# Where the routed rows of block one are added up: one-hot products on TensorE, or scatters into tables in memory

## The chip, the cores and the metric

One core of a Trainium2 chip runs the whole program in one launch. The metric is device time in microseconds (us): the median of three runs of the kernel before is 1165.6 us (1164.15 to 1166.62). One more execution was taken by the hardware profiler; every row below comes from it. Engines: PE is TensorE (PEld its weight loads), DVE VectorE, ACT ScalarE, POOL GpSimd, SP the engine that issues the plain DMAs.

## The reference, cut to what matters

Two transformer blocks work on 8 images of 16 x 16 tokens with 192 channels (2048 tokens). Block one is neighbourhood attention and then a mixture of experts: 32 experts, each token goes to 6 of them, an expert takes at most 48 tokens. Block two is a window-attention layer, then a causal attention with RMS norms and a second mixture of experts (16 experts, 2 per token). The change is at the end of block one's mixture:

```python
xb = x[token_buf].reshape(E, CAP, H)            # E = 32 experts, CAP = 48 slots each
gu = jnp.einsum('ech,ehf->ecf', xb, W_gate_up)
g, u = jnp.split(gu, 2, axis=-1)
yb = jnp.einsum('eci,eih->ech', jax.nn.silu(g) * u, W_down)
yb = yb * w_buf.reshape(E, CAP, 1)
routed = jnp.zeros((T, H), x.dtype).at[token_buf].add(yb.reshape(E * CAP, H))
return (routed + shared).reshape(B, S, H)
```

Every slot of every expert yields one weighted row of 192 numbers, and `routed` adds up to six such rows for each token. Empty slots have weight zero and token 0.

## The kernel before, in words

Four stages follow one another on the core; the engines' programs are written out by hand, each in its own order, and meet at semaphores.

**Stage A (to about 405 us)**, image by image: neighbourhood attention, router, shared expert. DVE stores each image's normalised rows (`a_row`), SP writes them to memory (`rows0`) and, on the same queue behind them, fills an eighth of block two's table `sorted_x` from a constant tile `empty` (4128 KB per image, L964). After the last image SP goes on to the weights of experts 4 and up (L966 to L978). POOL only takes roots here.

**Stage B (405 to 507 us)**: 16 pairs of experts lie in the two halves of the 128 partitions (64 slots each); `b_body(jj)` handles pairs 2jj and 2jj+1, so it runs eight times, and one run is called a step here. POOL first gathers the token rows of all pairs by 16 indirect DMAs (L1073). PE: gate and up products (L2006, L2011), transposes (L2025), down products (L2036) into bank M1. DVE: gate times up (L1473), then the product with the slot's weight from M1 (`y_f`, L1479), and the split of that product into three bf16 parts in `y0_all` (L1485 to L1488). PE's next down products wait for `b_yc`, which follows L1479 at once. Expert weights (1392 KB and 768 KB per pair) come through a ring of five slots; SP loads a slot again when PE has read it (`b_gu`, `b_y`).

**Combination.** A token's routed sum is a product with a one-hot matrix: POOL writes `comb_s` (16 instructions per half image, L1095: which slot belongs to which token, from `ids_rel`, which it lowers by 128 after each half image), and PE multiplies it with the three parts, 96 matmuls for an image (`c_comb`, L2056). Images 0 and 1 are combined between stages B and C. Images 2 to 7 are combined inside stage C.

**Stage C (507 to about 960 us)** runs `c_window(i)` and `c_causal(i)` for i = -1 to 7. `c_window(i)` holds window attention of image i+1 on PE, ACT and DVE, the rotation of image i's queries and keys on DVE (L1549 to L1558), and the combination of image i+2: on PE in pieces between the attention's units (the dictionary `extra`, L2119 to L2151), on DVE `combine(i+2)` (L1503: add the bank to the residual `x_all`, then the mean and variance, `w_var`) and `w_norm(i+2)` (L914). `c_causal(i)` is causal attention and the head of image i+2's window attention. POOL's order is a root, a half of the one-hot matrix, roots, the four scatters of `c_scatter` (L1107), the other half. Before the loop, DVE does `combine(0)`, normalisation, bias, split, `combine(1)`.

**Stage F** is block two's mixture over sorted rows; its scatters (L1144) and loads are not touched, but its semaphores are renamed.

Of the kernel before, what the change touches and what calls it, by code (L numbers as in the profile page):

```python
# [23 lines left out]
P = 128  # L24
B, IMG, C = 8, 16, 192
# [7 lines left out]
NPAIR = E0 // 2  # L33
DC0 = 4
# [12 lines left out]
WRING = 6  # L47
# [139 lines left out]
LINKS = {"A": 32, "B": 5}  # L187
# [17 lines left out]
def build(nc, d, out):  # L205
    ctx = ExitStack()
    with ctx:
# [92 lines left out]
        y0_all = y0_words.bitcast(BF16).rearrange("p (j s c) -> p j s c", j=NPAIR, s=3)  # L300
# [9 lines left out]
        def pair_w(j0, j1):  # L310
# [27 lines left out]
        ids_rel = sb("ids_rel", [P, NPAIR])  # L338
        scratch = sb("scratch", [P, 32])
# [22 lines left out]
        comb_s = [w.bitcast(BF16).rearrange("p (t j k) -> p t j k", t=2, j=NPAIR)  # L362
                  for w in (hT_words, R[:, at:at + SC * 2 * P])]
# [48 lines left out]
        sorted_x = nc.dram_tensor("sorted_x", [(NBLOCK + 4) * P, ROW1], F32)  # L412
        token_y = nc.dram_tensor("token_y", [2 * TOK + 2 * P, C], F32)
# [34 lines left out]
        for n in ("cf_loaded", "cb_loaded", "x0_loaded", "x1_loaded", "x_loaded", "wqkv_loaded", "wproj_loaded", "router_loaded",  # L448
# [4 lines left out]
                  "b_idf", "b_weights", "b_link", "b_done",  # L453
                  "c_onehot", "c_comb", "c_link", "c_var", "c_u", "c_ss", "c_rstd", "c_xn", "c_xT", "c_xTc",
                  "c_mr", "a_tT", "a_tTc", "b_xT", "b_xTc", "b_y", "b_yc", "f_xT", "f_xTc", "f_y", "f_yc", "f_gu", "f_silu", "f_h", "f_link", "f_stored0", "f_stored1",
                  "c_logits", "c_negmax", "c_expl", "c_pool", "c_masks", "c_rank", "c_ranked", "c_slots", "c_done", "w_var", "w_rstd", "w_xn", "w_xT", "w_xTc", "c_raw", "m_xT", "m_xTc",
                  "e_link", "e_tiles", "scattered0", "scattered1", "zeroed", "f_place", "f_go", "e_empty", "g_link", "g_out", "stored",
                  "back0", "back1", "back2", "back3"):
            s(n)
        for j in range(NPAIR // 2):  # L460
            s(f"b_rows{j}")
        for j in range(WSLOTS):
            s(f"weights{j}")
# [465 lines left out]
        def _(sp):  # L929
# [28 lines left out]
            sp.wait_ge(s("set"), 1)  # L958
# [50 lines left out]
            def rows_ahead(t, j):  # L1009
                load_rows(t + WRING, j, lambda: (sp.wait_ge(s("f_xT"), t + 1), sp.wait_ge(s("f_place"), t + 1)))  # L1010
# [33 lines left out]
        def _(pool):  # L1044
# [25 lines left out]
            pool.wait_ge(s("b_idf"), 1)  # L1070
# [21 lines left out]
            def c_onehot(i, t):  # L1092

                for j in range(NPAIR):
                    ins = nc.gpsimd.tensor_scalar(comb_s[i % 2][:, t, j, :], cst("iota_tok"), ids_rel[:, j:j + 1], None,  # L1095
                                                  ALU.is_equal)
                ins.then_inc(s("c_onehot"), 1)
                pool.wait_ge(s("c_onehot"), 2 * i + t + 1)
                link(nc.gpsimd.tensor_tensor(ids_rel[:, :], ids_rel[:, :], cst("back").to_broadcast([P, NPAIR]),
                                             ALU.add))  # L1100
# [9 lines left out]
            for t in range(2):  # L1110
                c_onehot(0, t)
            pool.wait_ge(s("b_y"), 6)
            for t in range(2):
                c_onehot(1, t)
# [3 lines left out]
            for i in range(-1, B):  # L1118
                if i >= 1:
                    c_root("h", i - 1)  # L1120
                if i >= 0 and i + 3 < B:
                    c_onehot(i + 3, 0)
                if 0 <= i < B - 2:
                    w_root(i + 2)
                if i < 0:
                    c_onehot(i + 3, 0)
                if i < 0:
                    c_onehot(i + 3, 1)
# [5 lines left out]
                if 0 <= i < B - 3:  # L1134
                    c_onehot(i + 3, 1)
# [172 lines left out]
        def _(dve):  # L1308
# [33 lines left out]
            nc.vector.memset(empty, 0.0).then_inc(s("e_empty"), 1)  # L1342
            dve.wait_ge(s("e_empty"), 1)
# [8 lines left out]
            dve.wait_ge(s("set"), 1)  # L1352
# [99 lines left out]
            nc.vector.tensor_copy(ids_rel[:, :], ids_f[:, :])  # L1452
            nc.vector.tensor_copy(ids_i[:, :], ids_f[:, :]).then_inc(s("b_idf"), 1)
# [14 lines left out]
            def b_body(jj, more):  # L1468
                link = Links(dve, s("b_done"), jj, LINKS["B"])
                for r in range(2):  # L1470
# [11 lines left out]
                def part(k):  # L1482
                    return y0_all[:, bass.ds(2 * jj, 2), k, :]
                nc.vector.memset(scratch[:, 14:15], 0.0).then_inc(s("b_yc"), 1)
# [866 lines left out]
```

## Time and profile before

| | |
|---|---|
| median of three runs | 1165.6 us (1164.15 to 1166.62) |
| the profiled execution | 1164.46 us, of which the span of the trace is 1162.5 us |
| busy over the span | PE 990.2 us (85%), DVE 689.5 (59%), ACT 525.4 (45%), POOL 319.5 (27%) |
| mean granted TensorE clock | 0.962 of full speed |
| DMA | 144.04 MB, mean 124 GB/s; in slices of 29 us between 412 and 416 GB/s at most |

The span is what the trace covers; 1.96 us of the profiled execution lie around it. Matmuls are pipelined, so PE's busy share says little by itself: what ends last in a stage is read from the chain of waits, and what an engine waited for from the number in brackets behind its row. The granted clock is 1.00 at 2.4 GHz and 0.50 at 1.2 GHz.

### The profile page before, as it was taken

Reading aid. Unit: us, or ns where it says so; the run is one execution under the profiler, and the core shown is the slowest. Engines: PE = TensorE matmul, PEld = TensorE weight load, DVE = VectorE, ACT = ScalarE, POOL = GpSimd, SP = SyncE. Lnnn points to the kernel's source line nnn. Section 1 sums busy time; section 2 is a strip of 40 time slices with the busy share of each in tenths; the row PEclk is TensorE's granted clock in tenths of the full one; section 3 lists DMA queues with packets and bytes.
Section 4 is the critical chain, followed back from the end, with each engine's and each line's share of the span. In section 5 each row is a group of like instructions: output and inputs, shape, how many; then the busy total and the mean of one; then the engine's idle time right before and its main releaser. Section 6 shows DMA issues by size and latency. Waiting matters only on the chain.

```text
span 1162.5 us, 25677 instructions
## 1 busy us (share of the span) xinstructions
PE 990.2 (85%) x9376; PEld 780.5 (67%) x9398; DVE 689.5 (59%) x2181; ACT 525.4 (45%) x1287; POOL 319.5 (27%) x514
## 2 busy tenths in 40 slices
PE   4799999999999879987879888889887769999991
PEld 2576776767767535565757676767766548989991
DVE  5686776866867423436466777776776564423334
ACT  0553634525436212204566767666667654222220
POOL 0000000000000083346544446474420221423331
PEclk9999999999999889998989999999998988999996
DMA  9150541513505499920000000000000029799935
GB/s 340 48 155 1 154 113 40 153 52 102 153 0 153 134 302 416 412 56 1 2 1 2 1 1 20 1 20 15 6 20 1 21 89 371 268 388 311 313 139 180
DMA packets 68852, 144.04 MB, mean 124 GB/s; under 512 B 4864, under 2 KB 55184, under 8 KB 66592
## 3 DMA queue, kind: packets, MB, share of 16 engines
q1 hardware_dynamic: 64208, 132.23, 33.9%
q0 software_dynamic: 4560, 10.69, 2.7%
q8 instruction: 53, 0.87, 0.3%
q14 instruction: 31, 0.25, 0.1%
HBM read 96.69 MB, written 46.20 MB: 123 GB/s over the span
## 4 chain that ended last, share of the span: by engine, by line
PE 48%; issue 17%; DVE 17%; ACT 8%; DMA 5%; POOL 4%; POOLq 0%; DVEq 0%; ACTq 0%; SPq 0%
PE bank L1919 8%; PE bank L644 5%; PE bank L667 4%; PE bank L2056 4%; DMA R<-in_ffn_gu 4%; DVE neg_max L745 3%; PE bank L709 3%; PE bank L598 3%; ACT R L774 3%; PE bank L1947 2%; PE bank L621 2%; PE bank L851 2%; ACT R L783 2%; PE bank L844 2%; DVE R L914 1%
## 5 line engine op out<-in xcount | busy, mean ns | idle before, releaser
L774 ACT ACTIVATE R<-bank,neg_max 128x128 f32<-128x128 f32 (+2 forms) x576 | 189.1, 401 | 85.4 <-DVE neg_max L745 84.0
L1095 POOL TENSOR_SCALAR R<-cf,ids_rel 128x128 bf16<-128x128 f32 x256 | 166.1, 667 | 39.4 <-PE bank L2036 38.8
L745 DVE TENSOR_REDUCE neg_max<-bank 128x2 f32<-128x352 f32 (+2 forms) x216 | 130.1, 610 | 57.9 <-PE bank L621 53.2
L644 PE MATMUL bank<-cf,R 128*128 128x128 f32 x864 | 136.5, 282 | 19.4 <-ACT R L783 14.8
L1047 POOL TENSOR_TENSOR rstd<-mean_var,cf 128x2 f32<-128x2 f32 x24 | 4.7, 196 | 447.0 <-DVE mean_var L909 447.0
L644 PEld LDWEIGHTS bank<-cf,R 128*128 128x128 f32 x864 | 98.0, 144 | 41.4 <-ACT R L774 22.1
L783 ACT ACTIVATE R<-bank 128x512 f32<-128x512 f32 (+1 forms) x216 | 102.6, 507 | 26.8 <-PE bank L644 26.8
L1919 PE MATMUL bank<-R 64*116 64x256 f32 (+1 forms) x512 | 97.7, 399 | 0.0
L797 ACT ACTIVATE R<-bank 128x1024 bf16<-128x1024 bf16 x72 | 71.2, 1021 | 53.9 <-PE bank L598 53.0
L598 PE MATMUL bank<-cb,R 128*128 128x128 bf16 x1008 | 71.1, 231 | 15.3 <-DVE R L575 15.3
L1919 PEld LDWEIGHTS bank<-R 64*116 64x116 f32 (+1 forms) x512 | 65.2, 180 | 26.4 <-issue 16.7
L621 PE MATMUL bank<-R 128*128 128x128 bf16 (+2 forms) x576 | 77.6, 238 | 6.0 <-ACT R L797 1.8
L1285 ACT ACTIVATE R<-bank 128x384 f32<-128x384 f32 x47 | 23.1, 491 | 125.4 <-PE bank L2239 125.4
L598 PEld LDWEIGHTS bank<-cb,R 128*128 128x128 bf16 x1008 | 64.8, 104 | 20.8 <-issue 10.2
L2056 PE MATMUL bank<-R 128*128 128x192 bf16 x768 | 70.9, 246 | 3.6 <-DVE R L1488 2.6
L2232 PE MATMUL bank<-xsT,R 128*128 128x128 f32 x564 | 69.1, 280 | 0.5 <-ACT xsT L1280 0.5
L2232 PEld LDWEIGHTS bank<-xsT,R 128*128 128x128 f32 x564 | 68.0, 197 | 0.9 <-ACT xsT L1280 0.9
L2056 PEld LDWEIGHTS bank<-R 128*128 128x128 bf16 x768 | 63.9, 98 | 4.5 <-DVE R L1488 3.0
L667 PE MATMUL bank<-R 128*32 128x128 f32 x1152 | 50.6, 283 | 14.9 <-ACT R L783 13.4
L621 PEld LDWEIGHTS bank<-R 128*128 128x128 bf16 x576 | 45.7, 99 | 25.4 <-issue 10.3
L1853 DVE TENSOR_TENSOR place_i<-places,cf 128x1 int32<-128x1 f32 x47 | 7.4, 159 | 89.6 <-DMA token_y<-y_f,place_i 89.6
L2248 PE MATMUL bank<-R 128*128 128x192 f32 x282 | 52.5, 337 | 6.4 <-DVE y_f L1856 6.4
(257 smaller groups left out, 1842.6 us busy)
## 6 DMA issues: line engine op xcount, KB each, us to landing
R<-in_ffn_w SPq DMA_DIRECT2D x48, 864.0 KB, 7.3
sorted_x<-cmp SPq DMA_DIRECT2D x8, 4128.0 KB, 17.2
R<-in_ffn_gu SPq DMA_DIRECT2D x16, 1392.0 KB, 21.3
R<-in_ffn_dn SPq DMA_DIRECT2D x16, 768.0 KB, 18.5
xs_words<-sorted_x SPq DMA_DIRECT2D x47, 129.0 KB, 5.4
R<-token_y SPq DMA_DIRECT2D x8, 384.0 KB, 6.1
rows<-R SPq DMA_DIRECT2D x8, 224.0 KB, 2.3
out_x<-x_all SPq DMA_DIRECT2D x16, 96.0 KB, 2.4
```

Source lines behind the costliest of these rows:

```text
L598: ins = nc.tensor.transpose(bank[:, :].bitcast(BF16)[:, (h * 2 + t) * P:(h * 2 + t + 1) * P], qk_parts[:, row, :, :].rearrange("p s e -> p ...
L621: ins = nc.tensor.matmul(bank[:, g * kw:(g + 1) * kw], q_ap(h, t), k_ap(a, h, k0, kw), start=not mask, stop=not mask or g == len(heads) - 1)
L644: ins = nc.tensor.transpose(PT[u % 2][:, at + g * P:at + (g + 1) * P], probs[:, u % 3, g * kw + c0:g * kw + c0 + P], ident)
L667: ins = nc.tensor.matmul(OB[t][j * HV:(j + 1) * HV, col:col + P], v_ap(a, h, vt), probsT[:, u % 4, at + g * P:at + (g + 1) * P], start=(k ...
L745: nc.vector.tensor_reduce(neg_max[:, u % 4, 0:g], score_bank(a, u)[:, 0:g * kw].rearrange("p (g k) -> p g k", g=g), AX, ALU.max, negate=Tr ...
L774: ins = nc.scalar.activation(probs[:, u % 3, g * kw:(g + 1) * kw], score_bank(a, u)[:, g * kw:(g + 1) * kw], ACT.Exp, bias=neg_max[:, u % ...
L783: copies_pt(lambda dst, src: nc.scalar.activation(dst, src, ACT.Copy), a, v).then_inc(psem("pta"), 1)
L797: nc.scalar.activation(qkT[:, h0:h0 + heads, :].rearrange("p h t -> p (h t)"), bank[:, :].bitcast(BF16)[:, 0:heads * 256], ACT.Copy, scale ...
L1095: ins = nc.gpsimd.tensor_scalar(comb_s[i % 2][:, t, j, :], cst("iota_tok"), ids_rel[:, j:j + 1], None, ALU.is_equal)
L1919: ins = nc.tensor.matmul(GATE[g % 3][part][0:DP0, c * 256:(c + 1) * 256], wsgu[rows, 2 if k else part, at:at + DP0], xnT_all[rows, k, :], ...
L2056: ins = nc.tensor.matmul(bank[:, t * C:(t + 1) * C], comb_s[i % 2][:, t, j, :], y0_all[:, j, k, :], start=(j == 0 and k == 0), stop=(j == ...
L2232: nc.tensor.matmul(GU[r][part][:, c * P:(c + 1) * P], w[:, part * FF + c * P:part * FF + (c + 1) * P], xsT[:, r, 0, :], start=(c == 0), st ...
```

## The change: what it does

The 96 matmuls per image, the one-hot matrices and the three-way split are gone. There are four new tables in memory, `routed_x[0..3]`, with a row of 192 floats for each token and 128 spare rows. SP fills them with zeros in stage A, behind the fill of `sorted_x`: four DMAs of 192 KB for each image. In step jj DVE writes the weighted product straight from the bank into one of two buffers `y0`, and POOL issues four indirect DMAs that add rows to memory (`compute_op=ALU.add`), 64 rows each: half of the partitions of one of the two pairs goes to one table. Each table gets a chain of eight such scatters; a link waits until the one before it on that table has landed (`routed{k}`). DVE's write of step jj waits for the four scatters of step jj-2. Empty slots go to the spare rows. When all 32 scatters have landed, SP reads the tables back, four loads of 192 KB for an image, two images deep. Images 0 and 1 are added up on DVE (four additions each); for images 2 to 7 POOL adds the four parts (three instructions, `c_sum`) and DVE adds the sum.

```diff
 # SP, stage A
             sp.dma_start(sx[NBLOCK - 1], empty).then_inc(s("zeroed"), 16)
+            for k in range(NACC):
+                sp.dma_start(routed_x[k][TOK:TOK + P, :], empty[:, 0:C]).then_inc(s("routed_zeroed"), 16)
             with sp.Fori(0, B) as i:
...
+                for k in range(NACC):
+                    sp.dma_start(routed_t[k][bass.ds(i, 1)].rearrange("a p t c -> (a p) t c"),
+                                 empty[:, 0:C].unsqueeze(1).to_broadcast([P, 2, C])).then_inc(s("routed_zeroed"), 16)
 # SP, behind the last weights of stage B
+            for k in range(NACC):
+                sp.wait_ge(s(f"routed{k}"), 16 * (NPAIR // 2))
+            for m in range(B):
+                if m >= 2:
+                    sp.wait_ge(s("w_var"), m - 1)
+                for k in range(NACC):
+                    sp.dma_start(routed[:, m % 2, k, :, :], routed_t[k][m]).then_inc(s(f"routed_loaded{m % 2}"), 16)
 # POOL, behind the gathers
+            pool.wait_ge(s("routed_zeroed"), 16 * NACC * (B + 1))
+            pool.wait_ge(s("b_link"), 6)
+            for jj in range(NPAIR // 2):
+                pool.wait_ge(s("b_yc"), jj + 2)
+                for k in range(NACC):
+                    r, h = divmod(k, 2)
+                    if jj:
+                        pool.wait_ge(s(f"routed{k}"), 16 * jj)
+                    pool.indirect_dma_start(out=routed_x[k][:, :],
+                                            out_offset=bass.IndirectOffsetOnAxis(ids_to[half(0), h, 2 * jj + r:2 * jj + r + 1], 0),
+                                            in_=y0[half(h), jj % 2, r, :], in_offset=None,
+                                            compute_op=ALU.add).then_inc(s(f"routed{k}"), 16)
 # POOL, stage C: c_onehot and its calls go, c_sum(i + 2) stands ahead of w_root(i + 2)
+            def c_sum(m):
+                pool.wait_ge(s(f"routed_loaded{m % 2}"), 16 * NACC * (m // 2 + 1))
+                if m >= 4:
+                    pool.wait_ge(s("w_var"), m - 1)
+                part = routed[:, m % 2]
+                for k in range(2):
+                    ins = nc.gpsimd.tensor_tensor(part[:, 2 * k, :, :], part[:, 2 * k, :, :], part[:, 2 * k + 1, :, :], ALU.add)
+                    link.inc(ins)
+                pool.wait_ge(s("c_pool"), link.base + link.k)
+                nc.gpsimd.tensor_tensor(routed_sum[:, m % 2, :, :], part[:, 0, :, :], part[:, 2, :, :], ALU.add)\
+                    .then_inc(s("c_sum"), 1)
 # DVE, stage B
                 dve.wait_ge(s("b_y"), jj + 1)
-                link(nc.vector.tensor_tensor(y_f[:, :, :], two(M1[:, 0:2 * C]),
-                                             wsl[:, bass.ds(2 * jj, 2)].unsqueeze(2).to_broadcast([P, 2, C]), ALU.mult))
...
-                link(nc.vector.tensor_copy(part(0), y_f[:, :, :]))
-                link(nc.vector.tensor_tensor(y_f[:, :, :], y_f[:, :, :], part(0), ALU.subtract))
-                link(nc.vector.tensor_copy(part(1), y_f[:, :, :]))
-                link(nc.vector.tensor_tensor(part(2), y_f[:, :, :], part(1), ALU.subtract))
+                if jj >= 2:
+                    for k in range(NACC):
+                        dve.wait_ge(s(f"routed{k}"), 16 * (jj - 1))
+                nc.vector.tensor_tensor(y0[:, jj % 2, :, :], two(M1[:, 0:2 * C]),
+                                        wsl[:, bass.ds(2 * jj, 2)].unsqueeze(2).to_broadcast([P, 2, C]), ALU.mult)\
+                    .then_inc(s("b_yc"), 1)
 # DVE, stage C
             def combine(m):
-                dve.wait_ge(s("c_comb"), 2 * m + 2)
-                link(nc.vector.tensor_tensor(image_x(m), image_x(m), two((T1 if m == 1 else M1)[:, 0:2 * C]), ALU.add))
+                if m < 2:
+                    dve.wait_ge(s(f"routed_loaded{m % 2}"), 16 * NACC)
+                    for k in range(NACC):
+                        link(nc.vector.tensor_tensor(image_x(m), image_x(m), routed[:, m, k, :, :], ALU.add))
+                else:
+                    dve.wait_ge(s("c_sum"), m - 1)
+                    link(nc.vector.tensor_tensor(image_x(m), image_x(m), routed_sum[:, m % 2, :, :], ALU.add))
                 ln_stats(link, m, s("w_var"), mean_var_w)
 # PE: c_comb and all its calls go
-            c_comb(0, 0, 2 * NPAIR)
-            c_comb(1, 0, NPAIR, T1)
             w_head(0)
-            c_comb(1, NPAIR, NPAIR + 4, T1)
```

The rest of the diff: DVE works out the target rows (`ids_to`, four small instructions behind `ids_i`) instead of `ids_rel`'s copy; the waits on `b_done`, `b_idf`, `e_empty` and `f_link` are folded into other semaphores (`b_link`, `set`, `f_place`).

## Rows read from the trace of the kernel before

**Rows 1.** The page, part 4: the chain that ended last, by line.
```profile
PE bank L1919 8%; PE bank L644 5%; PE bank L667 4%; PE bank L2056 4%; DMA R<-in_ffn_gu 4%; DVE neg_max L745 3%; PE bank L709 3%; PE bank L598 3%; ACT R L774 3%; PE bank L1947 2%; PE bank L621 2%; PE bank L851 2%; ACT R L783 2%; PE bank L844 2%; DVE R L914 1%
```
**Rows 2.** Stretches of stage B: us; PE, PEld, DVE, ACT, POOL busy; clock; DMA; GB/s.
```profile
395.00:411.00 16.00, 13.92 (x111) 10.82 (x109) 7.07 (x13) 3.28 (x5) 4.59 (x5) 1.00 1.10 287
411.00:440.60 29.60, 23.27 (x159) 11.27 (x161) 8.07 (x18) 6.45 (x10) 25.91 (x38) 0.83 0.99 321
440.60:490.00 49.40, 47.81 (x380) 25.18 (x376) 21.12 (x46) 9.79 (x18) 10.50 (x17) 1.00 1.01 422
```
**Rows 3.** The chain in order of time, 476 to 532 us: start, us, what.
```profile
476.75 22.82 DMA R<-in_ffn_gu
...
507.11 0.56 DVE y_f L1479
...
509.70 12.05 PE bank L2056 x144
...
523.19 2.61 PE bank L844 x8
...
531.64 0.55 DVE x_all L1506
```
**Rows 4.** Engines by stretch, stage C: windows of images 1, 2, 4, 6 and 7.
```profile
558.54:590.95 32.41, 25.12 (x273) 21.39 (x274) 18.00 (x60) 16.08 (x43) 12.42 (x23) 0.95 0.00 1
617.41:642.67 25.26, 21.94 (x256) 18.59 (x254) 16.02 (x52) 15.60 (x42) 13.16 (x21) 1.00 0.01 2
...
721.67:747.48 25.81, 21.95 (x256) 18.60 (x254) 18.13 (x60) 15.60 (x42) 12.33 (x21) 1.00 0.01 2
...
826.42:851.47 25.05, 21.95 (x256) 18.60 (x254) 16.55 (x60) 15.59 (x42) 1.82 (x4) 1.00 0.01 2
878.73:900.88 22.15, 16.36 (x159) 11.98 (x157) 15.14 (x54) 15.52 (x43) 0.91 (x2) 0.85 0.00 1
```
**Rows 5.** DMA queues (packets, MB, share of 16 engines), 411 to 440.6 us; gathers (L1073).
```profile
q1 hardware_dynamic: 959, 7.63, 73.1%
q0 software_dynamic: 768, 1.84, 25.3%
...
DMA to landing us min/median/max: 8.5/12.4/16.9
```
**Rows 6.** Scatters L1107, stage C (landing, first and fourth); their queue, 985 to 1140 us.
```profile
DMA to landing us min/median/max: 2.4/2.7/3.2
...
704.05 1.10 POOL L1107 DMA_INDIRECT sorted_x<-m_rows,slots  x1 [0.17 <-issue]
...
708.12 1.23 POOL L1107 DMA_INDIRECT sorted_x<-m_rows,slots  x1 [0.30 <-issue]
...
q0 software_dynamic: 2309, 4.88, 8.6%
```
**Rows 7.** SP in order of time, end of the run; landing from the page's part 6.
```profile
1144.02 6.22 SPq L1036 DMA_DIRECT2D R<-token_y  x8
...
rows<-R SPq DMA_DIRECT2D x8, 224.0 KB, 2.3
```
**Rows 8.** DVE in order of time: image 0's addition; w_norm of image 5; window of image 7.
```profile
517.93 0.55 DVE L1506 TENSOR_TENSOR x_all<-x_all,bank 128x384 f32<-128x384 f32 x1 [8.29 <-PE bank L2056]
...
743.46 0.67 DVE L914 TENSOR_SCALAR R<-x_all,mean_var_w,rstd_w 128x192 f32<-128x192 f32 x2
...
896.45 0.23 DVE L735 RECIPROCAL rden<-bank 128x12 f32<-128x12 f32 x1 [1.74 <-PE bank L675]
```
**Rows 9.** PE and DVE in order of time, window of image 1.
```profile
570.59 0.61 PE L825 MATMUL bank<-cf,R 128*96 128x128 f32 x4
...
565.73 0.74 DVE L1527 SCALAR_TENSOR_TENSOR R<-R,rstd,norm_w 128x192 f32<-128x192 f32 x2
```
**Rows 10.** Two stretches of stage C in the columns of rows 2.
```profile
532.20:538.90 6.70, 4.86 (x46) 4.86 (x47) 3.81 (x14) 2.42 (x3) 5.61 (x10) 0.50 0.01 2
...
887.20:893.90 6.70, 5.07 (x42) 3.24 (x43) 5.15 (x15) 5.76 (x19) 0.00 (x0) 0.50 0.01 2
```

More of the change, by code:

```diff
@@ L33 @@
 NPAIR = E0 // 2
+NACC = 4
 DC0 = 4
@@ L186 @@
 A_FIRST, A_TAIL = 7, 3
-LINKS = {"A": 32, "B": 5}
+LINKS = {"A": 32}
 C_ORDER = [("ln", 0), ("u", 0)]
@@ L412, in build @@
         sorted_x = nc.dram_tensor("sorted_x", [(NBLOCK + 4) * P, ROW1], F32)
+        routed_x = [nc.dram_tensor(f"routed_x{k}", [TOK + P, C], F32) for k in range(NACC)]
+        routed_t = [w[0:TOK, :].rearrange("(i t p) c -> i p t c", t=2, p=P) for w in routed_x]
         token_y = nc.dram_tensor("token_y", [2 * TOK + 2 * P, C], F32)
@@ L1090, in c_root @@
                     root(link, meansq[:, :], EPS6).then_inc(s("c_rstd"), 1)
[L1092 to L1100, printed above, removed]
+            def c_sum(m):
[9 more added lines that the diff above has]
+                    .then_inc(s("c_sum"), 1)
             def c_scatter(m):
@@ L1109, in c_scatter @@
                                                 in_=m_row(m)[:, t, :], in_offset=None).then_inc(s(f"scattered{m % 2}"), 16)
[L1110 to L1114, printed above, removed]
             w_root(0)
@@ L1120, in _ @@
                     c_root("h", i - 1)
-                if i >= 0 and i + 3 < B:
-                    c_onehot(i + 3, 0)
                 if 0 <= i < B - 2:
+                    c_sum(i + 2)
                     w_root(i + 2)
[L1125 to L1128, printed above, removed]
                 if i + 1 < B:
@@ L1451, in _ @@
             dve.wait_ge(s("b_link"), 2)
-            nc.vector.tensor_copy(ids_rel[:, :], ids_f[:, :])
-            nc.vector.tensor_copy(ids_i[:, :], ids_f[:, :]).then_inc(s("b_idf"), 1)
+            nc.vector.tensor_copy(ids_i[:, :], ids_f[:, :]).then_inc(s("b_link"), 1)
+            nc.vector.tensor_scalar(ids_rel[:, :], ids_acc[:, :, 2], -1.0, 1.0, ALU.mult, ALU.add).then_inc(s("b_link"), 1)
+            dve.wait_ge(s("b_link"), 4)
+            nc.vector.scalar_tensor_tensor(ids_to[:, 0, :], ids_rel[:, :], cst("place")[:, NT:NT + 1], ids_f[:, :],
+                                           ALU.mult, ALU.add).then_inc(s("b_link"), 1)
+            dve.wait_ge(s("b_link"), 5)
+            nc.vector.tensor_copy(ids_to[half(0), 1, :], ids_to[half(1), 0, :]).then_inc(s("b_link"), 1)
             dve.wait_ge(s("a_shared"), B)
@@ L1503, in combine @@
             def combine(m):
-                dve.wait_ge(s("c_comb"), 2 * m + 2)
-                link(nc.vector.tensor_tensor(image_x(m), image_x(m), two((T1 if m == 1 else M1)[:, 0:2 * C]), ALU.add))
+                if m < 2:
+                    dve.wait_ge(s(f"routed_loaded{m % 2}"), 16 * NACC)
+                    for k in range(NACC):
+                        link(nc.vector.tensor_tensor(image_x(m), image_x(m), routed[:, m, k, :, :], ALU.add))
+                else:
+                    dve.wait_ge(s("c_sum"), m - 1)
+                    link(nc.vector.tensor_tensor(image_x(m), image_x(m), routed_sum[:, m % 2, :, :], ALU.add))
                 ln_stats(link, m, s("w_var"), mean_var_w)
@@ L2044, in _ @@
                 b_body(jj, jj + 1 < NPAIR // 2)
-            pe.wait_ge(s("b_done"), LINKS["B"] * (NPAIR // 2))
             pe.wait_ge(s("wc_loaded"), 16 * 3)
             pe.wait_ge(s("wf_loaded"), 16 * 4)
-            def c_comb(i, n0, n1, bank=M1):
-                for n in range(n0, n1):
-                    t, j = divmod(n, NPAIR)
-                    if j == 0:
-                        pe.wait_ge(s("c_onehot"), 2 * i + t + 1)
-                    for k in range(3):
-                        ins = nc.tensor.matmul(bank[:, t * C:(t + 1) * C], comb_s[i % 2][:, t, j, :], y0_all[:, j, k, :],
-                                               start=(j == 0 and k == 0), stop=(j == NPAIR - 1 and k == 2))
-                    if j == NPAIR - 1:
-                        ins.then_inc(s("c_comb"), 1)
             def w_head(m, bank=S0):
@@ L2135, in first_head @@
                     c_head(0, O0)
[L2137 to L2139 removed]
                 if i == 0:
[L2141 removed]
+                    extra.update({0: lambda: await_(pe, WINDOW, "v", 1, 1), 2: first_head, 3: lambda: causal_qkv(0)})
                 else:
                     extra[1] = lambda: causal_qkv(i)
[L2144 to L2151 removed]
                 extra["turned"] = lambda: transpose_qk(pe, CAUSAL, i, n1=3)
```

65 lines of the change are left out of this document (19 added, 46 removed).

## The prediction, made before the changed kernel was run

> **What bounds the kernel now.** I read the chain of waits by line first. The one-hot products (L2056) are one of its largest entries, 4% or some 46 us of the span [rows 1]; so they lie on the path and are not hidden work. They sit in three places, and what they are worth differs in each. Then I read the stretches by time. Stage B: the DMA engines' share is 1.0 from 395 to 490 us, at 422 GB/s once the gathers are over [rows 2], and the chain runs through loads of gate and up weights, 22.8 us from slot free to landing [rows 3]. A step needs 2 x (1392 + 768) KB = 4.42 MB, 10.5 us at that rate; PE is busy 47.8 of 49.4 us there. So DMA and PE are level, DMA holds PE up at the end, and bytes added to this stage lengthen it. Between the stages the chain is 12 us of L2056 without a break [rows 3]. Stage C: the window of image 7, the only one without products, takes 22.15 us; the others take 25.05 to 25.81 [rows 4]. This pair of rows is the best price for what their removal brings there.
>
> **Stage A and B: zeros.** The zeros of images 0 to 6 lie in stage A's idle DMA time. Those of the last image (4 x 192 KB = 0.79 MB) go ahead of the weights on SP's queue into the saturated stretch; at the 287 GB/s of 395 to 411 us [rows 2] that is **+2.7 us**. Bounds 0 (if the ring's slack takes it) and 3.3 (at 240 GB/s).
>
> **Stage B: scatters.** 32 scatters of 64 rows of 768 B. Those of steps 0 to 5, 24 of them, fall into the saturated stretch. The trace shows no scatter that adds. Nearest row: the 16 gathers in the same stretch. From 411 to 440.6 us 7.63 MB of weights moved [rows 5], 18.1 us at 422 GB/s; 11.5 of 29.6 us are left, 0.72 us of all engines per gather of 128 rows. Half the rows gives 0.36 us. But a row that is added is also read first; 1.4 times that, **0.5 us each, 24 x 0.5 = +12 us**, is my value. Below: the scatters of stages C and F took 8.6% of 155 us for some 49 DMAs of 128 rows [rows 6], 0.27 us each, 0.14 for 64 rows: 3.4 us; and nothing, if the direction towards memory is free beside weights that come from it. Above: twice a gather, 1.44 us each: 35 us. The stage passes it on, since PE already waits for the last load.
>
> The add in memory, by the Trainium skill (page "Collectives: The Full Stack", section "The bandwidth ceiling: the fold count and why AG ≠ RS ≠ AR"), costs no time of its own but needs two source reads in place of one, on the same read ring. By that rule a scatter would cost twice half a gather, 0.72 us, and the term 17.3 us; no row here shows an adding DMA, so it stands among the rivals.
>
> The chains: POOL issues a step's four scatters 1.36 us apart (from 704.05 to 708.12 us for three [rows 6]), 5.4 us of a step of 10.5 to 12.5. The scatter waits queue nothing else on POOL: what is behind them (roots of image 0) needs their result anyway. DVE's write of step jj waits for the scatters of step jj-2, a whole step of slack, and PE's next down products wait for that write. The gathers took 8.5 to 16.9 us to land [rows 5], 16 of them in one queue; with four at a time I put a link under 11 us, so that the chains are not the bound. DVE's split (four instructions per step) goes at no gain: PE waited only for the product ahead of it, except after the last step.
>
> **From B to C.** Before: the product ends at 507.67, then split and matmuls, and image 0's addition starts at 517.93 [rows 3, 8]. After: the fourth scatter starts 0.2 + 3 x 1.36 us later (511.9). A plain scatter lands in 2.7 us on idle engines [rows 6]; I add 1.0 for the read: 515.6. SP issues loads 0.78 us apart (8 in 6.22) and 224 KB land in 2.3 us [rows 7]: four loads of 192 KB take 0.2 + 2.3 + 2.3 = 4.8 us: 520.4, **+2.5 us**. DVE then adds four times for image 0 and four times for image 1, both on the chain (the latter at 531.64 [rows 3]); three more each at 0.55 us and a link of 0.05 [rows 8]: **+3.6 us**. PE has no work from 507 to about 523 us. After 4 us without work the granted clock stood at 0.50 from 532.2 to 538.9 us [rows 10]; so image 0's query and key product (2.61 us on the chain [rows 3]) should run at 1.2 GHz: **+2.5 us**. Together **+8.6**. Bounds: 3.3 (landing in 2.4, loads in 3.1, no clock loss) and 15 (landing in 8.5 as the fastest gather, values behind it also at half clock).
>
> **Window of image 1.** Its products run without a break until 570.6 us, where image 0's normalised rows are transposed; these rows were there at 566.5 [rows 9]. Then DVE's sum for image 2 must wait for POOL, which has time. The next late thing is that transposition, so I take 570.6 - 566.5 less a copy on ACT that is later, **-3.4 us**; bounds -1 and -8.4 (all 96 products).
>
> **Windows of images 2 to 6.** Window 7 at 22.15 us already holds what goes wrong without products: PE runs at 0.50 from 887.2 to 893.9 us [rows 10], because it waits for DVE and ACT. It lacks what windows 2 to 6 keep: the addition and statistics (1.5 us on DVE, which fit into 1.74 us in which DVE waited there [rows 8]) and `w_norm`, 0.67 us, which stands ahead of the second normalisation on DVE. POOL's one-hot half took 10.5 us (12.33 against 1.82 busy) and slowed DVE: window 6 without it took 25.05, the others 25.5 in the mean [rows 4]. POOL's three sums of 384 columns, by that row 3 x 3 x 0.62 = 5.6 us, keep half of the 0.46: 0.23. So 22.15 + 0.67 + 0.23 = 23.05; windows 2 to 5 gain 2.46 each, window 6 2.0: **-11.8 us**. Bounds -5 (1 us each, if the sums come late on POOL) and -25 (3.36 each, and 1.6 more where the clock stays up). The readback of images 2 to 7 meets idle DMA (share 0.01 [rows 4]). In the causal parts I count nothing.
>
> **Sum:** 2.7 + 12 + 8.6 - 3.4 - 11.8 = +8.1 us on the profiled execution's 1164.46 us (span 1162.5 and 1.96 around it), so 1172.6. The median of the runs is 1.1 us above that execution; on it the forecast is **1173.7 us**.
>
> **Rivals.**
> 1. *The scatters ride along.* They write towards memory while the weights come from it, and a scatter of 49 KB finds gaps. Time 1161.7 + 24x for x us per scatter; it decides at x = 0.16, below which the change gains. With x = 0: 1161.7, **faster**; with 0.14: 1165.1. For it: stage F's cheap scatters [rows 6]. Against: share 1.0, and what the gathers cost in the same stretch [rows 2, 5].
> 2. *Each added row is read twice at full price*, 0.72 us per scatter, 24 x 0.72 = 17.3: 1179.0. For it: the gathers. Against: a scatter's own row is read from on-chip memory. This is the result of the Trainium skill's rule on added operands (the page named above).
> 3. *The chains bind.* A link that takes L us puts the last landing at 433 + 8 (L + 0.3), counted from the first product, seven steps of some 10.6 us ahead of the last; that passes the 530.3 us of my sum (515.6 and 14.7 of delay before it) at L = 11.9. With L = 13: 539.4, 9.1 us later, 1182.8. For it: 8.5 to 16.9 us to landing for the gathers [rows 5]. Against: those queued behind each other, which four scatters per step don't.
>
> **Chances.** Forecast 0.42 (its own range 1166 to 1181), rival 1 0.25, rival 2 0.13, rival 3 0.20. Within 0.2% (2.3 us) is what a measurement of this kernel can't tell from no change. Faster: 0.18 of rival 1 and 0.12 of the forecast where the windows gain towards their bound, 0.30. Same: 0.07 and 0.05, 0.12. Slower: 0.58. The range reaches from rival 1 with some more gain in the windows, 1159, to rival 3 at L = 13.9, 1190.
>
> **What would show it.** Stage B's last down product about 15 us later, with PE waiting for gate and up loads in every step: right; unmoved: rival 1. Landing of the adding scatters under 11 us in stage B, and POOL's waits ahead of them ended by DVE's product: right; ended by a scatter's own landing: rival 3. Image 0's first addition 13 us after DVE's last product. Five windows at about 23.1 us, each with a stretch at 0.50. The forecast is wrong if stage B grows by less than 7 us or the windows shrink by more than 3.4 us each.

## The result and the profile after

The changed kernel takes 1180.1 us (median of four runs, 1177.2 to 1181.3) against 1164.9 us of the kernel before, measured beside it: a ratio of 1.0124 (95% interval 1.0102 to 1.0147), slower by some 15 us. 1173.7 us had been foretold. All times and ratios here and below are of executions in the faster of the two states that the device shows; two of the ten runs of e7 (1176.4 and 1176.5 us) were in the slower one and are left out. The profiled execution took 1180.88 us, with a span of 1179.0 us, 16.5 more than before; TensorE's mean granted clock fell from 0.962 to 0.921. The two traces, cut at the same instructions (times in us):

| stretch | before | after | change | foretold |
|---|---|---|---|---|
| start to stage B's first transposes | 415.94 | 417.70 | +1.8 | 0 |
| from there to DVE's last weighted product | 91.17 | 101.98 | +10.8 | +14.7 |
| to the end of image 0's window | 51.43 | 60.00 | +8.6 | +8.6 |
| window of image 1 | 32.41 | 31.71 | -0.7 | -3.4 |
| causal part of image 0 | 26.46 | 25.38 | -1.1 | 0 |
| windows of images 2 to 6 | 127.08 | 120.18 | -6.9 | -11.8 |
| causal parts of images 1 to 5 | 134.24 | 136.08 | +1.8 | 0 |
| window of image 7 | 22.15 | 22.89 | +0.7 | 0 |
| the rest | 261.62 | 263.08 | +1.5 | 0 |

The first line isn't shown to be work of the change: the eleven kernels below that are built from the changed one reach that point between 413.6 and 417.0 us, and the kernel before lies among them.

The adding scatters (their line): instructions with minimum, median and maximum duration in ns, what POOL waited for ahead of them, who waited for them, landing.
```profile
L1103 POOL DMA_INDIRECT routed_x<-R,ids_to x32: 1392/1399/1471, 435.3 to 525.6; - x32
...
  DVE R L1508: 47.7, 8
  issue: 6.7, 22
  DMA routed_x<-R,ids_to: 1.1, 2
...
DMA to landing us min/median/max: 3.0/7.7/10.1
```
POOL waits for DVE's product, and for an earlier scatter only twice, 1.1 us in all; so the chains don't bind. What PE waited for in stage B (us in total, times, longest), and the product of the second, third, seventh and eighth step:
```profile
PE bank L2032 <- DMA R<-in_ffn_gu: 8.3, 5, 3.9
...
444.46 0.56 DVE L1508 TENSOR_TENSOR R<-bank,wsl 128x384 f32<-128x384 f32 x1 [2.43 <-PE bank L2062]
458.69 0.56 DVE L1508 TENSOR_TENSOR R<-bank,wsl 128x384 f32<-128x384 f32 x1 [2.43 <-PE bank L2062]
...
503.48 0.56 DVE L1508 TENSOR_TENSOR R<-bank,wsl 128x384 f32<-128x384 f32 x1 [2.43 <-PE bank L2062]
519.68 0.56 DVE L1508 TENSOR_TENSOR R<-bank,wsl 128x384 f32<-128x384 f32 x1 [2.07 <-PE bank L2062]
```
From one product to the next the steps take 10.5, 14.2, 10.5, 11.1, 11.6, 11.6 and 16.2 us. In the kernel before it is 10.5 us five times, 11.0 once and 11.8 for the last. So the loss isn't spread over the scatters: the third product and the last carry most of it. Stretches of stages B and C in the columns of [rows 2]; the first answers to that group, the second is the wait between the stages, the third lies in the window of image 3:
```profile
442.00:500.00 58.00, 52.35 (x407) 27.59 (x404) 12.40 (x23) 10.89 (x20) 27.99 (x20) 0.97 1.04 397
...
521.50:545.40 23.90, 5.36 (x11) 3.12 (x12) 4.32 (x13) 0.59 (x1) 5.53 (x6) 0.50 0.43 107
699.00:705.90 6.90, 6.25 (x52) 3.68 (x52) 5.31 (x15) 5.90 (x18) 0.00 (x0) 0.51 0.01 4
```
The chain of waits in order of time from the last expert's load on, which answers to [rows 3]:
```profile
482.91 26.85 DMA R<-in_ffn_gu
...
509.80 3.36 PE bank L2032 x8
...
519.68 0.57 DVE R L1508
...
520.51 1.40 POOL routed_x L1103
...
525.63 3.11 DMA routed_x<-R,ids_to
...
530.28 3.68 DMA R<-routed_x
...
534.08 0.57 DVE x_all L1529
...
535.86 0.56 DVE x_all L1529
...
541.12 4.98 PE bank L850 x8
```
The last load lands 26.85 us after its slot came free (22.82 before); PE then works at half clock (gate and up of the last step 3.36 us, 1.78 us in other steps), the four scatters take 1.7 us each from start to start, and the first addition comes 14.4 us after DVE's product. Image 0's query and key product, at 0.50, takes 4.98 us (2.61 before). Now stage C, in the columns of [rows 4]: windows of images 1, 2, 3, 4, 7, and the causal part of image 2 (the fourth row), which took 26.72 us at a clock of 1.00 before:
```profile
579.68:611.39 31.71, 19.59 (x178) 14.41 (x178) 19.73 (x60) 16.03 (x44) 5.69 (x9) 0.84 0.09 25
...
636.77:660.68 23.91, 17.03 (x162) 12.14 (x158) 17.31 (x52) 15.60 (x42) 4.93 (x7) 0.86 0.12 34
...
687.88:712.02 24.14, 17.10 (x160) 12.13 (x158) 18.24 (x60) 15.59 (x42) 4.75 (x7) 0.86 0.12 34
712.02:739.23 27.21, 24.75 (x245) 19.16 (x243) 19.80 (x69) 20.25 (x51) 6.16 (x8) 0.94 0.06 21
739.23:763.32 24.09, 17.00 (x160) 12.13 (x158) 18.30 (x60) 15.59 (x42) 4.80 (x7) 0.86 0.12 34
...
893.03:915.92 22.89, 16.95 (x160) 12.09 (x157) 15.14 (x54) 15.53 (x43) 0.91 (x2) 0.85 0.00 1
```
PE is busy 5 us less in each window, but the windows get only 1.05 to 1.72 us shorter. DVE's rows and then POOL's, in order of time, in the window of image 3:
```profile
693.97 1.24 DVE L1575 TENSOR_TENSOR xs_words<-R,cf 128x240 f32<-128x240 f32 x1 [1.51 <-ACT R L1243]
695.14 1.19 DVE L1575 TENSOR_TENSOR rope_s<-R,cf 128x240 f32<-128x240 f32 x1
...
697.73 0.40 DVE L1575 TENSOR_TENSOR xs_words<-R,cf 128x240 f32<-128x240 f32 x1
698.05 0.40 DVE L1575 TENSOR_TENSOR rope_s<-R,cf 128x240 f32<-128x240 f32 x1
...
693.00 1.95 POOL L1130 TENSOR_TENSOR R<-R 128x384 f32<-128x384 f32 x2
695.03 1.04 POOL L1133 TENSOR_TENSOR R<-R 128x384 f32<-128x384 f32 x1
```
The same rotation takes 1.24 and 1.19 us while POOL adds beside it, and 0.40 us when POOL has finished.

### The profile page after: what moved, and what is told of

The parts are those of the page before. It is cut to its first block, busy times and chain, and to the rows that moved or that the text cites. A ratio compares the mean times of both kernels' runs of the same rounds, so it can differ in the third digit from the quotient of the medians.

```text
span 1179.0 us, 24032 instructions
## 1 busy us (share of the span) xinstructions
PE 961.0 (82%) x8630; PEld 731.8 (62%) x8630; DVE 680.6 (58%) x2149; ACT 525.7 (45%) x1287; POOL 209.1 (18%) x292
## 4 chain that ended last, share of the span: by engine, by line
PE 48%; issue 16%; DVE 15%; ACT 9%; DMA 7%; POOL 4%; POOLq 0%; SPq 0%; DVEq 0%; ACTq 0%
PE bank L1945 8%; PE bank L650 7%; PE bank L673 5%; DMA R<-in_ffn_gu 4%; PE bank L715 3%; PE bank L604 3%; DVE neg_max L751 2%; PE bank L1973 2%; ACT R L780 2%; PE bank L627 2%; PE bank L850 2%; PE bank L857 2%; ACT R L789 2%; PE bank L681 2%; DVE R L920 2%
## 5 line engine op out<-in xcount | busy, mean ns | idle before, releaser
L650 PE MATMUL bank<-cf,R 128*128 128x128 f32 x864 | 147.9, 299 | 16.2 <-ACT R L789 11.5
L650 PEld LDWEIGHTS bank<-cf,R 128*128 128x128 f32 x864 | 106.0, 153 | 40.4 <-ACT R L780 18.1
L673 PE MATMUL bank<-R 128*32 128x128 f32 x1152 | 54.8, 300 | 36.7 <-ACT R L789 35.0
L627 PE MATMUL bank<-R 128*128 128x128 bf16 (+2 forms) x576 | 80.4, 245 | 4.3 <-ACT R L803 1.5
L627 PEld LDWEIGHTS bank<-R 128*128 128x128 bf16 x576 | 47.0, 101 | 29.6 <-issue 13.6
L673 PEld LDWEIGHTS bank<-R 128*32 128x32 f32 x1152 | 27.4, 114 | 56.6 <-issue 42.0
L850 PE MATMUL bank<-wqkv,R 96*128 96x384 f32 x128 | 52.5, 552 | 5.2 <-DVE R L872 3.6
L1103 POOL DMA_INDIRECT routed_x<-R,ids_to x32 | 44.9, 1402 | 55.5 <-DVE R L1508 47.7
## 6 DMA issues: line engine op xcount, KB each, us to landing
sorted_x<-cmp SPq DMA_DIRECT2D x8, 4128.0 KB, 16.5
```

The source lines that it names most:

```text
L627: ins = nc.tensor.matmul(bank[:, g * kw:(g + 1) * kw], q_ap(h, t), k_ap(a, h, k0, kw), start=not mask, stop=not mask or g == len(heads) - 1)
L650: ins = nc.tensor.transpose(PT[u % 2][:, at + g * P:at + (g + 1) * P], probs[:, u % 3, g * kw + c0:g * kw + c0 + P], ident)
L673: ins = nc.tensor.matmul(OB[t][j * HV:(j + 1) * HV, col:col + P], v_ap(a, h, vt), probsT[:, u % 4, at + g * P:at + (g + 1) * P], start=(k ...
L850: ins = nc.tensor.matmul(bank[:, 0:2 * C], src[:, k, t * P:(t + 1) * P], w[:, k, 0:2 * C], start=(k == 0), stop=(k == KC - 1))
```

## The experiments

Each was timed beside the kernel before; ratios are to it. "Distance" is from stage B's first transposes to DVE's last weighted product: 91.2 us before, 102.0 after. "Head" is from that product to the end of image 0's window: 51.4 and 60.0. Both come from one trace of each kernel. The changed kernel and e4 to e7 have the same code in stage B, and their distances are 102.0, 100.9, 102.0, 102.8 and 99.1 us; so a difference of one or two microseconds between two distances says nothing.

**Stage B: scatters, and what stands ahead of the weights.**

```diff
 # e1: instead of the indirect DMA
+                    nc.gpsimd.memset(routed_sum[:, 0, 0, k:k + 1], 0.0).then_inc(s(f"routed{k}"), 16)
```


> The 32 scatters are left out (POOL counts up the chains' semaphores with small memsets), so the routed rows are not added; zeros, readback and sums stay. Theory A, the scatters' bytes and packets slow the weights: DVE's last product comes at about 509 us instead of 519.7 (that of before, 507.1, and the 1.6 us by which the changed kernel entered stage B later), and the tail of 8.3 us between it and the first readback goes too: together some 19 us, about 1161 us. Rival B, the zeros ahead of the weights on SP's queue are the price: the last product stays at 517 us or later and only the tail goes, about 1171 us. Rival C, PE's half clock in the last step: last product at about 516.5 us.

1165.7 us, ratio 1.0003 (0.9979 to 1.0027). First transposes and last product:
```profile
414.65 0.45 PE L818 MATMUL bank<-cf,R 128*128 128x128 f32 x1 [5.14 <-DMA R<-rows,ids_i]
...
509.48 0.56 DVE L1505 TENSOR_TENSOR R<-bank,wsl 128x384 f32<-128x384 f32 x1 [2.07 <-PE bank L2059]
```
The distance is 94.8 us: on top of the zeros the scatters cost 7.2 us, 0.30 us for each of the 24; 3.7 us stay. The head falls to 53.7 us, 6.3 us of the 8.3 that I had expected, and the time by 14.4 us, not 19. Theory A holds; the 3.7 us that stay may be theory B, but they are no more than the spread.

```diff
 # e2: plain scatters
-                                            compute_op=ALU.add).then_inc(s(f"routed{k}"), 16)
+                                            ).then_inc(s(f"routed{k}"), 16)
```


> The scatters overwrite the target rows instead of adding (the sum over a token's rows is left out); number, sizes and order of the scatters stay. If the read of the added rows was what the weights paid for (my term of 0.5 us a scatter has 0.14 us of read in it), DVE's last product comes 24 x 0.14 = 3.4 us earlier, at 516.3, and the time is about 1176 us; by the rival that counted a whole second read, 24 x 0.36 = 8.6 us earlier, about 1171. If the packets alone count, whatever the target does, less than 1 us, about 1179.5.

1173.5 us, 1.0077 (1.0048 to 1.0106). DMA packets by size and queues (packets, MB, share of 16 engines) from 440 to 498 us, first of the changed kernel, then of this one:
```profile
DMA packets 4508, 23.02 MB, mean 397 GB/s; under 512 B 649, under 2 KB 1967, under 8 KB 3220
...
q1 hardware_dynamic: 2830, 21.85, 91.5%
q0 software_dynamic: 1670, 1.07, 12.3%
```
```profile
DMA packets 3713, 24.39 MB, mean 421 GB/s; under 512 B 675, under 2 KB 675, under 8 KB 2360
...
q1 hardware_dynamic: 3031, 23.28, 96.0%
q0 software_dynamic: 675, 1.03, 4.8%
```
With 21 and 20 scatters issued in those 58 us, one takes 0.34 us of all engines if it adds and 0.14 us if it doesn't. The bytes of one are the same in both, the packets are not: between 512 B and 2 KB there are 1318 with the add, about one for each of the 64 rows of a scatter (768 B in the trace), and none without it, where four rows go in one packet (3072 B). So the add comes with a packet for every row; whether a second read has a part in its price, no run tells.

The distance is 100.8 us, 1.2 less, which is within the spread: the last step again waited 3.7 us for its load and ran at half clock from 503.5 us on. The head is 2.5 us shorter: POOL is done with a plain scatter in 0.90 us, and the last lands in 2.2 instead of 3.1 us. So a gain of 8.6 us in stage B is not borne out; whether the 3.4 us of my own term are there, one trace can't tell.

```diff
 # e3: zeros of image 7 ahead of the loop over images, not in its last round
+            for k in range(NACC):
+                sp.dma_start(routed_t[k][B - 1], empty[:, 0:C].unsqueeze(1).to_broadcast([P, 2, C])).then_inc(s("routed_zeroed"), 16)
...
-                for k in range(NACC):
+                for k in range(NACC if more else 0):
 # e8: the same, and the last eighth of sorted_x there too
+            sp.dma_start(sz[B - 1], empty.unsqueeze(1).to_broadcast([P, E1 * REG // B, ROW1])).then_inc(s("zeroed"), 16)
 # e11: e8 with the memsets of e1.    e10: kernel before, sorted_x as in e8
```


> The zeros of the last image's rows (four DMAs of 192 KB) go out before stage A's first image instead of behind the last one, so nothing but the weights stands on SP's queue there. Theory B, these 0.79 MB hold the ring of weights back: without scatters the step from the second to the third product took 15.5 us instead of 11.0, and the last product came 94.9 us after the first transposes against 91.2 in the kernel before; then that distance falls from 102.0 to about 98.3 us here and the time by 3.7, to about 1176. Rival, the scatters take up the slack as soon as the weights come earlier: the distance stays above 101, about 1179.5 us.

1177.2 us, 1.0101 (1.0067 to 1.0134); distance 100.8 us. The distance is nearer to the rival's: with the scatters there, moving the zeros brings 1.2 us, which can't be told from nothing. The time, between the two that I had set, doesn't decide: its interval overlaps that of the changed kernel.

> As the run with the zeros of the last image early, and the fill of block two's table for the last image (4128 KB, which the kernel before has at the same place) goes early too. If bytes ahead of the weights are what stage B's start pays for, the first gathers land sooner than 10.9 us after their issue and the ring is ahead: the last product less than 95 us after the first transposes and the transposes 2 to 5 us earlier, about 1170 us. If PE's own 10.5 us a step and the scatters bound the stage, it is like the run with the zeros alone, 1176 to 1179 us.

1170.3 us, 1.0040 (1.0022 to 1.0058); first transposes at 414.4 us, distance 95.8 us, a little above the 95 that I had set. What held the ring of weights back was less the zeros than the whole of the 5.0 MB ahead of it on SP's queue: the first weights were issued from 393.2 us on instead of 407.6.

> The run with both fills early, without the 32 scatters (the routed rows are not added). With the fills gone from SP's queue, the last product came 95.8 us after the first transposes; without scatters too it should come after 90 to 91.5 us (eight steps of 10.5 us and the start), so that the scatters of the saturated stretch cost 4.3 to 5.8 us, 0.2 us each. If they cost the 7.2 us that they cost with the fills in place, 88.6 us. If they cost nothing and the last load is late for another reason, 95 us.

The distance is 89.6 us (a single run, 1158.5 us). The last two products:
```profile
493.96 0.56 DVE L1513 TENSOR_TENSOR R<-bank,wsl 128x384 f32<-128x384 f32 x1 [2.43 <-PE bank L2067]
503.85 0.56 DVE L1513 TENSOR_TENSOR R<-bank,wsl 128x384 f32<-128x384 f32 x1 [2.07 <-PE bank L2067]
```
Without the fills, the scatters cost 6.2 us against e8, 0.26 us each, or 4.5 us, 0.19 each, against e12 below, which has the same stage B and a distance of 94.1; my 4.3 to 5.8 lies among these. Here every step but the last takes 10.5 us and the last 9.9: PE sets the pace and waits for no load. In e8 five steps still take 10.5 us, and the last two 11.5 and 15.1: what the scatters cost shows in the last loads, and the half clock of the last step is in it.

> The kernel before, with only the last image's 4128 KB of block two's table filled before stage A's first image. It tells what part of the gain of the run with both fills early has nothing to do with the scatters. PE's steps there took 10.5 us, but for 11.0 and 11.8 in two of them, so if PE bounds that stage B the most that can go is 1.8 us there and 1.5 us ahead of it: 1161 to 1164 us. If the fill held the weights back throughout, 8 to 10 us: 1155 us.

1162.7 us, 0.9972 (0.9954 to 0.9989); distance 88.6 us. The kernel before gains 2 to 3 us by moving the fill, the changed one 7 (e3 to e8), or 10 with the zeros. My reading, which the runs fit but don't prove: a fill takes from a stage what slack it has, and the scatters had used that up.

**Stage C: POOL's sums or the clock.**

```diff
 # e4: POOL adds the parts of image m one part of stage C earlier, behind the root of u
-                    c_sum(i + 2)
...
+                if i + 3 < B:
+                    c_sum(i + 3)
```


> POOL's three sums for images 2 to 7 move from the start of a window, where they stand beside DVE's rotation, to the causal part before it, behind the root of u. Theory D, POOL's sums hold DVE up (1.24 and 1.19 us for two rotations that took 0.41 and 0.40 before): the windows of images 3 to 6 go from 24.1 to 22.5 us, all in all 8 to 10 us less, about 1171 us. Rival E, the windows are set by the stretch at half clock of PE: the windows lose 0.5 us at most, about 1177 us or more.

1173.2 us, 1.0080 (1.0050 to 1.0109). DVE's rotation in the window of image 3, and that window's row:
```profile
690.02 0.41 DVE L1576 TENSOR_TENSOR xs_words<-R,cf 128x240 f32<-128x240 f32 x1 [1.51 <-ACT R L1244]
690.35 0.40 DVE L1576 TENSOR_TENSOR rope_s<-R,cf 128x240 f32<-128x240 f32 x1
```
```profile
683.93:706.36 22.43, 16.81 (x159) 12.13 (x158) 16.60 (x60) 15.59 (x42) 1.81 (x4) 0.85 0.13 36
```
The windows of images 2 to 6 take 113.5 us instead of 120.2: POOL's three adds had cost 1.3 us in each. Theory D holds, with 6.7 us instead of the 8 to 10 expected. The clock is still 0.85.

```diff
 # e5: idle products at three keys of the window, images 2 to 7
+                    for key in ((2, "transposed"), 3, (3, "transposed")):
+                        extra[key] = lambda: (i >= 2 and pe.wait_ge(s("c_ranked"), i - 1), pad(12))
```


> PE gets 36 idle products (12 at three of the places where the one-hot products stood, 3 us in all, results unused) in the windows of images 2 to 7, into its gap of 5.3 us. Theory E, what the windows lack is the clock: the stretch of 6.8 us at 0.50 goes from each of them and the windows of images 3 to 6 go from 24.1 to about 22.3 us; 8 to 11 us less in all, about 1170.5 us. Rival D, DVE sets the pace: the clock is 1.00 and the windows stay at 24 us, about 1180 us.

1178.3 us, 1.0122 (1.0086 to 1.0158). Windows of images 3 and 4, and the causal part between them:
```profile
684.93:708.85 23.92, 18.40 (x195) 14.40 (x194) 18.24 (x60) 15.37 (x42) 4.76 (x7) 0.93 0.13 35
708.85:735.53 26.68, 23.17 (x244) 18.05 (x243) 19.78 (x69) 20.15 (x51) 6.17 (x8) 1.00 0.06 21
735.53:760.44 24.91, 19.64 (x195) 14.92 (x194) 18.28 (x60) 15.47 (x42) 4.80 (x7) 0.86 0.11 33
```
The clock did not come to 1.00 in the windows, so theory E was not put to its test there; the time fits D. The causal part at 1.00 takes 26.68 us against 27.2 at 0.94: a stretch of 3.4 us at half clock costs half a microsecond there.

```diff
 # e7: PE adds the four parts; c_sum leaves POOL
+                for t in range(2):
+                    for k in range(NACC):
+                        ins = nc.tensor.matmul(M1[:, t * C:(t + 1) * C], ident, routed[:, m % 2, k, t, :],
+                                               start=(k == 0), stop=(k == NACC - 1))
```


> The four parts of images 2 to 7 are added on PE (eight products of f32 with the identity, 128 x 192 each, some 2.7 us per image, into the bank that held the one-hot products) in place of POOL's three sums. Theory D (POOL's sums hold DVE up): the windows of images 3 to 6 go from 24.1 to 22.4 us as where the sums were only moved; with PE busy in its gap the stretch at half clock gets shorter too, down to 21.5 us if that binds: 1169 to 1172 us in all. Rival: PE's additions come into the path as the idle products did (24.9 us in two windows), and the windows stay at 24 us: 1179 us.

1168.4 us in the median, 1.0025 (0.9993 to 1.0058), with runs from 1157 to 1173. The windows of images 2 and 3:
```profile
632.83:654.55 21.72, 16.85 (x175) 13.25 (x174) 15.81 (x52) 15.34 (x42) 1.79 (x4) 1.00 0.13 37
681.24:703.06 21.82, 16.86 (x176) 13.24 (x174) 16.60 (x60) 15.34 (x42) 1.79 (x4) 1.00 0.13 37
```
With those of images 4 to 6, of 21.8 us each, that is 2.2 us less each than after: 1.3 by POOL's absence, as in e4, and 0.9 (0.5 to 1.6 by window) that goes with the clock at 1.00. PE's 2.8 us of adding lie in its gap. The trace is of one of the shorter runs (1164.1 us, mean clock 0.944); the longest of these, of 1173 us, had 0.931 to 0.935, so that every window ran at 1.00 there too is not shown.

**The head.**

```diff
 # e6
+            pad(192, T1[:, 0:C])
             w_head(0)
 # e12: e9, and
+            pad(160, T1[:, 0:C])
+            pe.wait_ge(s("routed_loaded0"), 16 * NACC)
+            pad(56, T1[:, 0:C])
             w_head(0)
...
+            pad(108)
 # SP in e12: image 0's four loads each wait for their own table only
```


> PE gets 192 idle products (16 us at full clock, results unused) between stage B's last down product and image 0's first transposes, where it waits 19 us for the scatters and the readback. Theory F, the clock at 0.50 from 521.5 to 545.4 us is on the path: image 0's query and key product goes from 4.98 to about 2.6 us, the transposes and the next products shrink too, and the stretch from DVE's last product to image 0's window end goes from 60.0 to about 55.5 us, about 1175.5 us in all. Rival G, the additions and the readback set the head whatever the clock: 59 us or more, 1179 us.

1180.0 us, 1.0124 (1.0097 to 1.0151). PE in order of time:
```profile
518.05 16.01 PE L2076 MATMUL bank<-cb 128*128 128x192 bf16 x192
538.15 1.10 PE L831 MATMUL bank<-cf,R 128*96 128x128 f32 x4 [4.09 <-DVE R L920]
539.93 5.49 PE L850 MATMUL bank<-wqkv,R 96*128 96x384 f32 x8 [0.68 <-ACT R L836]
```
The idle products ended 4.1 us too soon; the clock stood at 0.50 again from 536.4 us on, and the head took 62.4 us. The run settles nothing on theory F.

> The sums on PE and both fills of the last image early, together. They act in different stages, so their gains should add: 2.3 us from each of the windows of images 2 to 6 and some 8 us in stage B, 1160 us (1157 to 1163), level with the kernel before or below it. Rival, the earlier stage B leaves the windows in another phase of the clock and part of the gain is given back: 1165 us or more.

1162.0 us, 0.9959 (0.9934 to 0.9983), runs from 1151 to 1166. Stage by stage both gains are there in the trace (distance 94.3 us, windows 21.8 us). The median lies 3 us above what they add up to, 1158.6, which is within the intervals of the ratios. The trace is of a run of 1155.9 us; the longer runs had the lower mean clock (1151.2 us at 0.953, 1165.7 at 0.934).

> As the sums on PE with both fills early; PE also gets idle products that this time last until image 0's normalised rows come (160 after the last down product, 56 after the readback, 108 behind image 0's value product), and SP reads image 0's part of each table back as soon as that table's chain has ended. Theory F, the half clock of the head (521 to 545 us) costs: the stretch from DVE's last product to image 0's window end falls from 60 to about 54 us, 6 us less than the run before this one. Rival G, DVE's chain of additions and splits sets the head: 58 us or more.

1150.1 us (1147.2 to 1152.8), 0.9847 (0.9820 to 0.9874): faster than both kernels. The chain of waits in the head:
```profile
510.11 17.93 PE bank L2070 x216
528.04 0.70 PE bank L831 x4
...
529.40 2.85 PE bank L850 x8
...
533.55 8.91 PE bank L2070 x108
```
The head takes 54.3 us instead of 59.7 (e9) and the window of image 1 29.7 instead of 31.7. The query and key product is back at 2.85 us, and the clock stood at 1.00 from 504 to 576 us. The loads by table went with it, but the traces tell the two apart: the first addition comes 12.7 us after DVE's product instead of 14.3, and image 0's transposes 17.9 instead of 19.6; so 1.7 us of the 5.3 lie ahead of the transposes, where the loads act, and 3.6 behind them, where only the clock differs. The window of image 1 has the same code in both, with 13.7 us at half clock in e9 and 3.4 in e12; its 2.0 us go with the clock too. So theory F holds, with 3.6 us in the head where I had expected 6. The medians of e9 and e12 lie 11.9 us apart, more than these 7.3; the mean clocks (0.934 to 0.953 in e9's runs, 0.957 to 0.963 in e12's) point at other stages, but no trace of a longer run of e9 shows where.

## Why the prediction came out near, and where its steps were off

The direction and the place were right: stage B and the head lose more than the windows win. The sum (+8.1) was 8.4 short of the +16.5 of the profiled execution, by steps that erred both ways: stage B lost 3.9 us less than foretold, the windows of images 1 to 6 gained 7.6 less, and the stretches that I had put at nothing came out 4.7 longer together. That the total came near owes something to luck.

- *Scatters, +12:* too much. The stage grew by 10.8 us with the zeros in it; the scatters' own part is 7.2 us with the fills in place, 4.5 to 6.2 with them gone, and 9.6 if the zeros alone are gone (e3 against the kernel before), each from two single traces. A scatter costs 0.19 to 0.40 us, not 0.5. Half a gather (0.36 us) overrated a plain scatter: its 0.14 us is what the scatters of stages C and F gave [rows 6], which I had as a lower bound. I had read the gather from what the weights lost; its queue's own share in [rows 5], 25.3% of 29.6 us for 16, is 0.47 us, or 0.23 for half. The factor for the add (1.4) underrated it: 0.34 against 0.14 is 2.4. That two errors nearly met is luck.
- *The stage passes it on:* not as I had said. The sign that I had set, PE waiting for loads in every step, did not come: five waits, 8.3 us in all, and two steps of seven at PE's own 10.5 us. As I read it now, PE sets the pace while the ring of weights has slack, and the third and the last product are late because it had none left.
- *Zeros, +2.7:* 1.2 us (e3) or 3.7 us (e1), neither clear of the spread. It isn't a term that adds: the larger part of the same delay is the fill ahead of them.
- *Rival 1* (the scatters ride along) is out: without them the time is that of the kernel before. *Rival 3* (chains) is out by POOL's waits and by landings of 10.1 us at most. *Rival 2* (each added row read twice) named the time that came nearest, 1179.0, but not by its mechanism: its 17.3 us started from half a gather, and stage B grew by 10.8 with the zeros. By the Trainium skill ("Collectives: The Full Stack", section "The bandwidth ceiling: the fold count and why AG ≠ RS ≠ AR"), the add in a collective needs two source reads. The trace here shows neither that nor the contrary: the add takes 2.4 times the engines' time, but the queue's bytes for one scatter are the same as without it, and its packets hold one row instead of four.
- *From B to C, +8.6:* measured +8.6, term by term within 1.2 us. The tail to the first addition grew by 3.6 (foretold 2.5), as the scatters start 1.70 us apart and not 1.36, and land in 3.1 us and the loads in 3.7; six adds of 0.59 us are 3.5; the clock took 2.4 on image 0's product, as foretold. Together that is 9.5, so 0.9 came back elsewhere. e12 shows that the clock was worth more than this one product: 3.6 us in the head.
- *Window of image 1, -3.4:* -0.7. I took the transposition of image 0's rows as the next late thing; what came was POOL's sum for image 2 at 586.6 us beside DVE's normalisation (two instructions 2.2 us, 0.74 before [rows 9]) and 10.2 us at half clock in place of 3.4. The clock I had put at nothing here; between e9 and e12 it is worth 2.0 us.
- *Windows of images 2 to 6, -11.8:* -6.9, and here the step failed. I priced POOL's sums by the slowing that the one-hot instructions had caused, 0.23 us per window. But those one-hot instructions had left DVE's rotation nearly alone (0.41, 0.40, 0.63 and 0.40 us in the window of image 3), while the three f32 adds make it 1.24 and 1.19 and stand at the start of the window, where DVE is the bound. Moved away (e4), the windows fell by 1.3 us each, to 22.7 in the mean, below the 23.05 that I forecast.
- *Causal parts, nothing:* +1.8 in this trace. The stretch at half clock is not only in the window: one of 3.4 us follows in each of these causal parts, half a microsecond each. But it need not: in e1, e3 and e6, whose stage C is unchanged, the causal parts of images 1 to 4 take 26.7 us at a clock of 1.00, and the windows are no longer for it (23.9 us in that of image 3). From image 2's window to image 6's those traces are 2.9 us shorter than the changed kernel's, so that this part of its loss is no fixed price of the change.

## What to carry to other kernels

Work that leaves TensorE can cost its clock: before taking fill-in products out, see which waits they covered, and give the gap other useful work (here the sums themselves). Ask of each instruction that moves to POOL what DVE runs beside it, and read DVE's own durations there. In a stretch that DMA saturates, look first at what stands ahead of the weights on the queue: how much a transfer costs depends on how much slack is left. And before a difference of two traces is called a price, look at how far traces of kernels with the same code in that stage lie apart.

## What the runs showed of the hardware that I had not expected

- An indirect DMA that adds 64 rows of 768 B keeps POOL 1.40 us, a plain one 0.90. The adding ones send every row of 768 B as a packet of its own (1318 for 21 scatters), the plain ones four rows in one (335 of 3072 B for 20), with the same bytes for each scatter.
- Two f32 multiplications of 128 x 240 on DVE took 1.24 and 1.19 us beside POOL's f32 additions of 128 x 384, and 0.40 alone.
- After 16 us of dense products came 4.1 us of none (e6); in them, at 536.4 us, TensorE's clock fell to 0.50, and it stood there for 10.2 us, although real work began again at 538.2.
- Four DMAs of 192 KB behind the fill of 4128 KB held SP's queue for 13.1 us, where before the first load of weights had stood there for 9.2; the first weights were issued by 408.3 us instead of 403.1.
